# An LSTM and a spiking layer: h in two halves, and the spikes compared with the threshold less the drive

## The diff under test

The scan, the tanh of c and the product that gives h each become two instructions, one for each half of the units, and c lies in two PSUM banks. The f product waits for each half of h by itself. The g product, and the copy into its bank, now also wait until c has been halved. In the spiking layer GpSimd does one more operation for each step, left = threshold - drive. VectorE compares rec with left, and adds rec and drive to u behind that, where before it compared u with 1 behind the addition.

```diff
         pair_ps = ctx.enter_context(nc.psum_tensor("pair_ps", [128, 2, 512], F32))
         unit_ps, g_bank = pair_ps[:, 0], pair_ps[:, 1]
-        it_ps, c_tanh = unit_ps[:, 0:HB], unit_ps[:, 2 * HB:2 * HB + KB]
+        it_ps, c_tanh = unit_ps[:, 0:HB], pair_ps[:, :, 2 * HB:2 * HB + BATCH]
         ig_ps = pair_ps[:, :, 0:HB].rearrange("p n (k r) -> p n k r", r=C)
-        scan_flat = unit_ps[:, HB:HB + 3 * KB]
-        scan = scan_flat.rearrange("p (m s) -> p m s", s=3)
+        scan_flat = pair_ps[:, :, HB:HB + 3 * BATCH]
+        scan = scan_flat.rearrange("p k (b s) -> p k b s", s=3)[:, :, :, 2]
...
-            product(f_ps, ROWS, lambda k: h_left(slot, k, at), wh_sb, False, F).then_inc(f_summed, 1)
+            for k in range(HALVES):
+                pe.wait_ge(h_ready, HALVES * t + k + 1)
+                last = product(f_ps, ROWS, lambda k: h_left(slot, k, at), wh_sb, False, F, halves=(k,))
+            last.then_inc(f_summed, 1)
...
+            if s > 0:
+                pe.wait_ge(forget_parts, 2 * t + 1)
...
         def dve_spike(dve, slot, vv, lstm=True):
+            if not lstm:
+                dve.wait_ge(u_ready, vv + 1)
             dve.wait_ge(rec_summed, vv + 1 + EARLY)
             turn(rec[:, :, :], rec_ps).then_inc(u_parts, 1)
             if lstm:
                 dve_c()
             dve.wait_ge(u_parts, 2 * (vv + 1))
+            nc.vector.tensor_tensor(spikes[:, :, slot, :], rec[:, :, 0:BATCH], by_half(left[:, :]),
+                                    ALU.is_gt).then_inc(s_ready, 1)
             nc.vector.tensor_tensor(by_half(u[:, :]), rec[:, :, 0:BATCH], by_half(drive[:, :]),
                                     ALU.add).then_inc(u_ready, 1)
-            dve.wait_ge(u_ready, vv + 2)
-            nc.vector.tensor_scalar(spikes[:, :, slot, :], by_half(u[:, :]),
-                                    THRESHOLD, None, ALU.is_gt).then_inc(s_ready, 1)
...
-            nc.vector.tensor_tensor_scan(scan_flat, mul_line, add_line,
-                                         0.0, ALU.mult, ALU.add).then_inc(c_ready, 1)
+            for k in range(HALVES):
+                lanes = slice(3 * BATCH * k, 3 * BATCH * (k + 1))
+                nc.vector.tensor_tensor_scan(scan_flat[:, k, :], mul_line[:, lanes], add_line[:, lanes],
+                                             0.0, ALU.mult, ALU.add).then_inc(c_ready, 1)
...
-            dve.wait_ge(h_parts, 2 * (t + 1))
-            nc.vector.scalar_tensor_tensor(out=h_of(s + 1), in0=gate_o, scalar=1.0, in1=by_half(c_tanh),
-                                           op0=ALU.add, op1=ALU.mult).then_inc(h_ready, 1)
+            for k in range(HALVES):
+                dve.wait_ge(h_parts, (HALVES + 1) * t + k + 2)
+                nc.vector.scalar_tensor_tensor(out=h_of(s + 1, k), in0=gate_o[:, k, :], scalar=1.0, in1=c_tanh[:, k, :],
+                                               op0=ALU.add, op1=ALU.mult).then_inc(h_ready, 1)
         def dve_c():
-            nc.vector.tensor_scalar(c_half[:, :], scan[:, :, 2], 0.5, None, ALU.mult).then_inc(forget_parts, 1)
+            nc.vector.tensor_scalar(by_half(c_half[:, :]), scan, 0.5, None, ALU.mult).then_inc(forget_parts, 1)
...
-                nc.scalar.activation(c_tanh, scan[:, :, 2], ACT.Tanh, scale=0.5).then_inc(h_parts, 1)
+                for k in range(HALVES):
+                    act.wait_ge(c_ready, HALVES * t + k + 1)
+                    nc.scalar.activation(c_tanh[:, k, :], scan[:, k, :], ACT.Tanh, scale=0.5).then_inc(h_parts, 1)
             act.wait_ge(i_next_ready, t0 + STEPS)
...
+            act.wait_ge(forget_parts, 2 * (t0 + STEPS) + 1)
             nc.scalar.activation(g_ps, g_next[:, :, 0:ROWS], ACT.Copy).then_inc(g_set, STEPS)
...
             nc.scalar.activation(o_ps, o_next[:, :, 0:ROWS], ACT.Copy).then_inc(o_set, STEPS)
...
-                                    wy[:, :, BATCH * slot:BATCH * (slot + 1)], ALU.add).then_inc(u_parts, 1)
+                                    wy[:, :, BATCH * slot:BATCH * (slot + 1)], ALU.add).then_inc(drive_ready, 1)
+            pool.wait_ge(drive_ready, vv + 1)
+            nc.gpsimd.tensor_tensor(left[:, :], threshold[:, :], drive[:, :], ALU.subtract).then_inc(u_parts, 1)
 
         def pool_out(pool, step, stored):
```

More of the change, by code:

```diff
@@ L112, in build @@
         decay = sb("decay", [128, KB])
+        left = sb("left", [128, KB])
+        threshold = sb("threshold", [128, KB])
         u = sb("u", [128, KB])
@@ L138, in last_h, with h_of @@
             return s if s else STEPS
-        def h_of(slot):
-            return h_pad[:, slot, :, PAD:PAD + BATCH]
+        def h_of(slot, k=slice(0, HALVES)):
+            return h_pad[:, slot, k, PAD:PAD + BATCH]
         h_chunk = h_pad[:, 1:STEPS + 1, :, PAD:PAD + BATCH].rearrange("p s k b -> p k s b")
@@ L202, in build @@
         decay_ready = sem("decay_ready")
+        drive_ready = sem("drive_ready")
         u_parts = sem("u_parts")
@@ L300, in gate_set @@
                     pe.wait_ge(signal, t0)
-            pe.wait_ge(h_ready, t + 1)
             gate_set(f_set, 1)
-            product(f_ps, ROWS, lambda k: h_left(slot, k, at), wh_sb, False, F).then_inc(f_summed, 1)
+            for k in range(HALVES):
+                pe.wait_ge(h_ready, HALVES * t + k + 1)
+                last = product(f_ps, ROWS, lambda k: h_left(slot, k, at), wh_sb, False, F, halves=(k,))
+            last.then_inc(f_summed, 1)
             gate_set(i_set, 2)
@@ L440, in act_chunk @@
                                      ACT.Tanh, scale=0.25).then_inc(h_parts, 1)
-                act.wait_ge(c_ready, t + 1)
-                nc.scalar.activation(c_tanh, scan[:, :, 2], ACT.Tanh, scale=0.5).then_inc(h_parts, 1)
+                for k in range(HALVES):
+                    act.wait_ge(c_ready, HALVES * t + k + 1)
+                    nc.scalar.activation(c_tanh[:, k, :], scan[:, k, :], ACT.Tanh, scale=0.5).then_inc(h_parts, 1)
             act.wait_ge(i_next_ready, t0 + STEPS)
@@ L446, in act_chunk @@
             act.wait_ge(g_next_ready, t0 + STEPS)
+            act.wait_ge(forget_parts, 2 * (t0 + STEPS) + 1)
             nc.scalar.activation(g_ps, g_next[:, :, 0:ROWS], ACT.Copy).then_inc(g_set, STEPS)
             act.wait_ge(o_next_ready, t0 + STEPS)
-            act.wait_ge(h_parts, 2 * (t0 + STEPS) - 1)
+            act.wait_ge(h_parts, (HALVES + 1) * (t0 + STEPS) - HALVES)
             nc.scalar.activation(o_ps, o_next[:, :, 0:ROWS], ACT.Copy).then_inc(o_set, STEPS)
@@ L494, in pool_chunk @@
         def pool_chunk(pool, ending, more, t0, stored=None):
-            pool.wait_ge(h_ready, t0 + 1)
+            pool.wait_ge(h_ready, HALVES * (t0 + 1))
             pool.wait_ge(x_kept, t0)
@@ L634, in _ @@
             nc.vector.memset(c_half[:, :], 0.0).then_inc(forget_parts, 1)
+            nc.vector.memset(threshold[:, :], THRESHOLD).then_inc(setup, 1)
             nc.vector.memset(scan_mul[:, :, 0], 0.0).then_inc(setup, 1)
@@ L639, in _ @@
             nc.vector.memset(h_pad[:, :, :, :], 0.0).then_inc(setup, 1)
-            dve.wait_ge(setup, 5)
+            dve.wait_ge(setup, 6)
             dve.wait_ge(small_in, 16)
@@ L649, in _ @@
                 ALU.max, ALU.min).then_inc(setup, 1)
-            dve.wait_ge(setup, 9)
-            for signal in (h_ready, u_ready):
-                nc.vector.sem_inc(signal, 1)
+            dve.wait_ge(setup, 10)
+            nc.vector.sem_inc(h_ready, HALVES)
+            nc.vector.sem_inc(u_ready, 1)
             for n, (ps, gate) in enumerate(((f_ps, 0), (i_ps, 1))):
```

## What the kernel has to compute

```python
# layer 0, LSTM, h0 = cond, c0 = 0
a = x_t @ Wx + b + h @ Wh                 # [2, 1024], gates i, f, o, g
c = sigmoid(f) * c + sigmoid(i) * tanh(g)
h = sigmoid(o) * tanh(c)
y = x + hs
# layer 1, spiking, u0 = s0 = cond
u = a * (u - s) + (1 - a) * (y_t @ W.T + s @ Vz)   # a = clip(alpha), Vz = V without its diagonal
s = (u - 1 > 0)
out = y + ss
```

## Baseline

| | before |
|---|---|
| median of 3 runs | 1935.38 us (1935.29 to 1937.73) |
| the profiled execution's own time | 1934.12 us |
| its span in the profile | 1932.3 us |
| PE busy | 1866.8 us (97%) |
| DVE busy | 1654.2 us (86%) |
| POOL busy | 957.4 us (50%) |
| ACT busy | 934.6 us (48%) |
| PE idle before the f product | 49.8 us, of it 47.1 on h (L373) |
| DVE idle before the turn of f (L337) | 9.6 us, of it 9.5 on the f product |
| busy from 999.00 to 1006.36 us, one chunk | PE 7.18, DVE 6.42, POOL 3.71, ACT 3.62 us |

### Its profile

One profiled execution on the slowest core, in us unless ns is written; L12 is line 12 of the kernel. 1 busy time (PEld: TensorE's weight loads), 2 busy tenths in 40 slices (PEclk: granted clock), 3 DMA queues, 4 the chain that ended last, 5 costly groups with the idle time before them and its releaser, 6 DMA issues. The chain is left out here.

```text
span 1932.3 us, 312106 instructions
## 1 busy us (share of the span) xinstructions
PE 1866.8 (97%) x135565; PEld 1683.7 (87%) x135565; DVE 1654.2 (86%) x10006; ACT 934.6 (48%) x5636; POOL 957.4 (50%) x4368
## 2 busy tenths in 40 slices
PE   8999999999999999999999999999999999999998
PEld 6888888888888888888888888888888888888887
DVE  4888888888888888888888888888888888888887
ACT  2444444444444444444444444444444444444453
POOL 3454545455545454554545554545454545455544
PEclk7999999999999999999999999999999999999999
DMA  2000000000000000000000000000000000000000
GB/s 73 3 2 2 2 2 2 2 2 2 2 2 2 2 2 2 2 2 2 2 2 2 2 2 2 2 2 2 2 2 2 2 2 2 2 2 2 2 2 3
DMA packets 74895, 7.78 MB, mean 4 GB/s; under 512 B 73984, under 2 KB 74112, under 8 KB 74624
## 3 DMA queue, kind: packets, MB, share of 16 engines
q1 hardware_dynamic: 74736, 7.38, 2.8%
q10 hardware_dynamic: 144, 0.20, 0.0%
HBM read 5.45 MB, written 2.10 MB: 4 GB/s over the span
## 5 line engine op out<-in xcount | busy, mean ns | idle before, releaser
L225 PE MATMUL o_ps<-h_pad,wh_sb 128*32 128x2 f32 x32768 | 483.7, 174 | 0.0
L215 PE MATMUL rec_ps<-v_sb,spikes 128*2 128x64 f32 x16400 | 466.4, 219 | 5.8 <-DVE spikes L331 3.8
L215 PE MATMUL f_ps<-wh_sb,h_pad 128*8 128x64 f32 x16384 | 423.0, 220 | 49.8 <-DVE h_pad L373 47.1
L225 PE MATMUL pair_ps<-h_pad,wh_sb 128*32 128x2 f32 x32768 | 465.4, 172 | 0.0
L225 PEld LDWEIGHTS pair_ps<-h_pad,wh_sb 128*32 128x32 f32 x32768 | 431.1, 111 | 0.0
L429 ACT ACTIVATE tf<-rec_ps 128x4 f32<-128x4 f32 x1024 | 177.8, 174 | 510.7 <-DVE rec_ps L337 510.7
L215 PE MATMUL i_ps<-wh_sb,h_pad 128*8 128x64 f32 x16384 | 419.7, 219 | 2.8 <-issue 2.8
L225 PEld LDWEIGHTS o_ps<-h_pad,wh_sb 128*32 128x32 f32 x32768 | 398.2, 108 | 0.0
L215 PEld LDWEIGHTS f_ps<-wh_sb,h_pad 128*8 128x8 f32 x16384 | 238.5, 89 | 131.6 <-DVE h_pad L373 105.3
L215 PEld LDWEIGHTS rec_ps<-v_sb,spikes 128*2 128x2 f32 x16400 | 248.9, 83 | 72.9 <-DVE spikes L331 5.0
L465 POOL TENSOR_TENSOR drive<-decay,wy 128x4 f32<-128x4 f32 x1024 | 208.0, 203 | 169.3 <-DVE wy L317 73.6
(11 more groups left out here) (77 smaller groups left out, 2470.6 us busy)
## 6 DMA issues: line engine op xcount, KB each, us to landing
x_load<-x SPq DMA_DIRECT2D x257, 8.0 KB, 1.6
out<-out_unit SPq DMA_DIRECT2D x256, 8.0 KB, 1.4
wx_sb<-wx SPq DMA_DIRECT2D x1, 1024.0 KB, 4.9
wh_sb<-wh SPq DMA_DIRECT2D x1, 1024.0 KB, 7.0
eye_sb<-eye SPq DMA_DIRECT2D x1, 256.0 KB, 3.2
v_sb<-v SPq DMA_DIRECT2D x1, 256.0 KB, 3.5
noteye_sb<-noteye SPq DMA_DIRECT2D x1, 256.0 KB, 4.0
wt_sb<-wt SPq DMA_DIRECT2D x1, 256.0 KB, 5.7
```

The lines of the kernel that those rows point to most:

```text
L215: last = nc.tensor.matmul(ps[C * j:C * j + rows, 0:HB], left(k), w[:, k, lo:lo + HB], start=start and k == 0, stop=k == HALVES - 1, skip_g ...
L225: last = nc.tensor.matmul(ps[C * j:C * (j + 1), m, cols], w[:, k, lo:lo + C], right(k), start=start and m == 0 and k == 0, stop=k == HALVE ...
```

## Measured

New time over old: 1.0269, so slower.

The change made the kernel slower: 1987.66 us (1987.34 to 1988.97, four runs) against 1935.34 us (1935.12 to 1937.73, four runs). The ratio is 1.0269, with a 95% interval of 1.0254 to 1.0283, or 52.3 us, which is 0.204 us for each of the 256 chunks.

The account below looks back on a forecast made before the run. The prediction took the ring from one h to the next, 1.84 us a step with TensorE nearly full, as the bound. 46 us lost through GpSimd less 10 to 20 us gained gave 1965 us, between 1915 and 2015.

Parts of the forecast that it names:

- GpSimd's subtraction as the loss: Spiking layer: left late behind the drive, delaying comparison and turn of f 0.06 and 0.12 us in two steps, 46 us.
- the earlier comparison "pays for the second scan and the second h": VectorE: comparison no longer waits for u, where it started 0.19 us behind it; this offsets the added scan and h.
- the gain of the halves: Scan to h: first half of h at most 0.03 us earlier, second 0.05 later but covered by TensorE; 10 to 20 us.
- TensorE's lack of a gap in the third step: Third step of a chunk: TensorE has no gap to give up, which limits the gain; no separate size given.
- the prediction's sum: Whole kernel: 0.18 us times 256 chunks, 46 us of loss, less 10 to 20 us of gain, giving 1965 us.

## Review

### Why the prediction was right and where it was wrong

**Main cause, by runs.** The change costs 52.3 us (1935.34 to 1987.66). Two things that come with the halves account for most of it. The halves of c lie in two PSUM banks, one of them that of g, so ScalarE's copy of the next chunk's sums into that bank must wait until c has been read for halving: these waits alone, put on the kernel before, took it from 1933.41 to 1948.77 us, and in the change itself, halving c one instruction earlier in one of four steps brought the ratio from 1.0269 down to 1.0171. And the second scan stands ahead of VectorE's turns of wy and of g's sums, for which TensorE's input products wait: one more small scan on the kernel before, read by nobody, took it from 1933.41 to 1960.47 us.

15 and 27 us make 42 of the 52. That they add up in this way is argued, and shown by no run. Step by step the change loses about 0.09 us a chunk in the first step, where the copy is late, and 0.10 in the second and third, whose input products wait for a turn, which is 23 and 26 us; it gains 5 us in the fourth and loses 10 where VectorE's loop turns back. The late copy costs more in the change than alone, since the second h also pushes the halving of c, from 0.08 to 0.13 us behind the f product. A kernel with one scan of 12 elements and without the new waits, but with tanh of c in halves to SBUF, still took 1963.07 us against 1932.09. There tanh took 170 ns into SBUF where it takes 157 into PSUM, and in one step of four the first half of h took 0.20 us in place of 0.16, so it had costs that the change has not, and it isolates nothing.

The banks are also why the waits can't be left out. The Trainium skill, in "PSUM — Partial Sum Buffer", section "PSUM bank collisions raise a hardware error", says that two engines must not touch one bank in the same quadrant of partitions at once, reads included, and that code should guard by bank and quadrant and not by address. No run here shows a collision; what the runs show is the price of the guard, 15 us by itself. Halves of c in one bank were not tried.

**Right: the direction and about the size.** Slower was forecast, at 1965 us within 1915 to 2015, and 1987.66 came. The forecast rested on a cause that the runs refute, so that the time lay near it was luck: a loss of another origin happened to be of about the same size.

**Wrong: GpSimd's subtraction as the loss.** The prediction expected left, GpSimd's new result, to come late behind the drive in two of four steps, and with it the comparison, u and VectorE's turn of the f sums, 0.18 us a chunk or 46 us. The first half came true: left started 0.28 us behind the drive, and the comparison stood at 0.25 and 0.32 us behind the f product in the two steps. The second half did not: u follows the comparison by 0.08 us and the turn of f follows u by 0.08, so the turn kept its place 0.48 us behind the f product, the place that it has wherever it waits for the f product. The forecast had the comparison at 1004.45 and the turn of f at 1004.73, 0.06 us late, so it put 0.28 us between the two, where 0.16 were measured; the two instructions behind the comparison do not wait for it, and so follow faster than u and the comparison of the kernel before, of which the second waited 0.19 us for the first. With the spiking part of the change alone, the subtraction and the earlier comparison, the kernel took 1933.03 us against 1933.41. The way over left was near to binding: with the change's copy into the bank of g made early again, it held the turn of f back by 0.02 us in one step of four.

**Wrong: the earlier comparison "pays for the second scan and the second h".** It pays behind h: the halves without the spiking part took 1.0333 times the time of the kernel before, the whole change 1.0269, so in the change it is worth 0.6% though it is worth nothing alone. But the second scan stands ahead of the turns, where no time was saved. The prediction named the turn of wy only as one thing more that could make the drive late; what waited for it was TensorE, which then reached the next f product after h did: h started 1.61 us behind its f product, no later than before, and the next f product stood at 1.89 in place of 1.84.

**Too favourable: the gain of the halves.** 10 to 20 us was forecast, from a first half of h up to 0.03 us earlier and a second half 0.05 us later. The first half came 0.02 us earlier, and the second ended 0.08 us later than the whole h did. One step of four, that without a turn for TensorE and without the late copy, became 0.02 us shorter, 5 us in all. The prediction gave TensorE's lack of a gap in the third step as a reason against a gain there; it was a reason for a loss as well.

**Missed: the waits for the halved c.** They stand in the diff, and the prediction's sum had no term for them; alone they cost 15 us. In the kernel before the copy began 0.17 us ahead of the f product, and c was halved 0.08 us behind it (1002.43 against 1002.35 in its trace, with the copy at 1002.18), so a wait on c had to push the copy, and those rows would have told so.

**Left open: VectorE's loop edge.** Every four chunks VectorE's loop turns back between the scan and h. Tanh of c and h there, before and then after:

```profile
729.70 0.16 ACT L442 ACTIVATE pair_ps<-pair_ps 128x4 f32<-128x4 f32 x1
...
730.01 0.16 DVE L373 SCALAR_TENSOR_TENSOR h_pad<-to,pair_ps 128x4 f32<-128x4 f32 x1 [0.34 <-ACT pair_ps L442]
```

```profile
719.59 0.27 ACT L459 ACTIVATE pair_ps<-pair_ps 128x2 f32<-128x2 f32 x2
...
720.05 0.27 DVE L389 SCALAR_TENSOR_TENSOR h_pad<-to,pair_ps 128x2 f32<-128x2 f32 x2 [0.38 <-ACT pair_ps L459]
```

From the tanh to h it is 0.31 us before and 0.46 us after, where other steps have 0.19 in both. That is 0.15 us in 64 chunks, 10 us. The halves without the spiking part show 0.29, the spiking part alone 0.31, and the kernel with the spiking part, tanh and h in halves, but one scan and no new waits, 0.31 too. So it needs the halves with their second scan or waits, and the spiking part, together. In this one step the spiking part costs, 2.20 us with it and 2.02 without. What in the loop's code makes it so was not isolated.

### What to carry to other kernels

When an instruction is split on an engine whose queue is full, look at everything that stands behind the split in that queue, not only at the chain it is meant to shorten: here a turn moved by 0.07 us made another engine's filler work late, and that engine was then the last to be ready. When data moves to another PSUM bank, every other user of that bank gets a wait, and each such wait is to be priced from the rows: when does the new user let go, when did the old one start. And a small operation added on an engine that seems to be late is no loss as long as what stands behind it waits for something else.

### What the runs showed of the hardware

Splitting is dear for small tiles: on VectorE a scan took 192 ns for 12 elements and 178 on the mean for 6, h 159 ns for 4 elements and 156 for 2. The Trainium skill, in "VectorE: DVE Perf Modes", section "The TRN2 errata — SBUF-src ops pay a fixed extra latency per instruction", says that VectorE's instructions with a source in SBUF pay a fixed cost for each instruction. These rows agree: half the elements took 14 and 3 ns off. In the queue, however, a second small instruction that waits for nothing costs less than its duration: u started 0.08 us behind the comparison, the small scan that was added to the kernel before 0.10 behind the scan of c, while the comparison in the kernel before, which waited for u, started 0.19 behind it.

ScalarE's tanh of two elements from PSUM took 157 ns into PSUM and 170 ns into SBUF. The Trainium skill, in "ScalarE: Activation LUTs", section "Step-by-step: what each stage is for", calls PSUM the nearer destination for ScalarE, and the two rows agree.

ScalarE's copy into the bank of g, of the same shape, took 168 ns before and 187 ns after and with the waits alone. The wait is not the reason, as it took 188 ns in the kernel with one scan and no new waits too; what is, no run tells. VectorE's turn back of its loop added 0.11 us to one step before and 0.27 after.
